# Sparse search: three eights before the branch, largest scores on GpSimd, the dropped products one slot later

### What does this kernel compute?

```python
scores = jnp.einsum('bhqd,bhkd->bhqk', Q, K) / np.sqrt(d)
k_keep = int(s * (1.0 - SPARSITY))
vals, idx = jax.lax.top_k(scores, k_keep)
sparse = jnp.zeros((n, s), scores.dtype).at[rows, idx.reshape(n, k_keep)].set(vals.reshape(n, k_keep)).reshape(b, H, s, s)
attn = jax.nn.softmax(sparse, axis=-1)
out = jnp.einsum('bhqk,bhkd->bhqd', attn, V)
```

### What does the change do?

The eights of tiles 0 to 2 are taken ahead of the branch. `largest` and its half of `stat` are computed on GpSimd, in `choose`, from the scores of the group one step earlier than before; VectorE's other half of `stat` is written in one operation, without `thr_all`, with the factor -0.5 folded into `solved` and `plain` on GpSimd. TensorE's products with the kept values and with the dropped values are split in two functions, and the second is issued in the next slot, behind the scores of that slot and before its `g_p`.

```diff
         LAG = 1
+        AHEAD = 3
         HALF = 64 + ROWS
-        OLD, NEW = 42, 11
+        OLD, NEW = 45, 11
...
                     def choose():
 
                         wait(pool, s_cnt, COUNTS * g)
+                        for k in range(2):
+                            wait(pool, s_cf[k], TILES // 2 * g)
                         wait(pool, s_sp, g - 2)
...
                         did(pool.tensor_scalar(low[:, par, :], nt[:, par, :], 0.0, None, ALU.is_ge))
+                        at = (r - 1) % QUADS * TILES
+                        did(pool.tensor_tensor(largest[:, :], rmax[:, par, :], m.mean[:, batch(1), at:at + TILES], ALU.add))
+                        wait(pool, s_fl, g - 2)
+                        wait_own()
+                        did(pool.tensor_scalar(stat[:, par, :, :, 1].rearrange("p t i -> p i t"),
+                                               largest[:, :].rearrange("p (i t) -> p i t", t=TB), 0.0, -1.0, ALU.max, ALU.mult))
                         did(pool.tensor_scalar(ext[:, par, 0:TILES, 0], nt[:, par, :], -1.0, None, ALU.mult))
...
-                        did(pool.tensor_tensor(solved[:, par, :], sel[:, :], ok_v[:, 0:1].to_broadcast([P, TILES]), ALU.mult))
-                        wait_own()
-                        did(pool.tensor_scalar(plain[:, par, :], solved[:, par, :], -1.0, 1.0, ALU.mult, ALU.add))
-                        wait_own()
-                        did(pool.tensor_tensor(fail[:, par, :], wide[:, :], plain[:, par, :], ALU.mult), s_cfin)
+                        did(pool.tensor_tensor(picked[:, :], sel[:, :], ok_v[:, 0:1].to_broadcast([P, TILES]), ALU.mult))
+                        wait_own()
+                        did(pool.tensor_scalar(solved[:, par, :], picked[:, :], -0.5, None, ALU.mult))
+                        did(pool.tensor_scalar(plain[:, par, :], picked[:, :], 0.5, -0.5, ALU.mult, ALU.add))
+                        wait_own()
+                        did(pool.tensor_tensor(fail[:, par, :], wide[:, :], picked[:, :], ALU.subtract), s_cfin)
...
-                    def values(ch, back):
+                    def kept_values(ch, back):
...
                             pe.matmul(u_p[0][COL * i:COL * i + COL, :], vq[:, qr, ch, i, :], w[:, ch % 2, i, :],
                                       start=(ch == 0), stop=(ch == TB - 1))
+
+                    def dropped_values(ch, back):
+
+                        qr = (r - back) % 2
                         for i in range(QUAD):
                             mm = pe.matmul(u_p[1][COL * i:COL * i + COL, :], vpq[:, qr, ch, i, :], drop[:, ch % 2, i, :],
                                            start=(ch == 0), stop=(ch == TB - 1))
...
+                        if s == LAG + 3 and ends(g):
+                            dropped_values(TB - 1, 4)
+                        if s:
+                            back, k = late(s - 1)
+                            if keys(g, back) and k % QUAD == 2 and k >= QUAD:
+                                dropped_values(k // QUAD - 1, back)
                         if s == LAG + 2 and ends(g):
-                            values(TB - 1, 4)
+                            kept_values(TB - 1, 4)
...
                             if i == 2 and ch >= 1:
-                                values(ch - 1, back)
+                                kept_values(ch - 1, back)
...
                         for _ in range(FINALS[s]):
-                            eight(tile)
+                            if tile >= AHEAD:
+                                eight(g, q, tile)
...
                         released(dve, g, "flag")
-                        wait_own()
                         for k in range(2):
                             wait(dve, s_cf[k], TILES // 2 * (g - 1))
-                        at = (r - 2) % QUADS * TILES
-                        did(dve.tensor_tensor(largest[:, :], rmax[:, q, :], m.mean[:, batch(2), at:at + TILES], ALU.add))
-                        wait_own()
                         wait(dve, s_flag, g - 1)
...
                         dve.max(ext[:, q, TILES, 1:9], score_v[:, :]).then_inc(s_fin, 1)
+                        for j in range(AHEAD):
+                            eight(g, q, j)
                         any_flag = dve.value_load(flags[0:1, 0:1], min_val=0, max_val=2 * P)
...
-                        did(dve.scalar_tensor_tensor(thr_all[:, :], solved[:, q, :], thr[:, TILES:], thr_plain[:, :], ALU.mult, ALU.add))
-                        wait_own()
                         st, sr = stat[:, q, :, :, :], stat_rest[:, :, :, :]
+                        by_head = lambda x: x.rearrange("p (i t) -> p i t", t=TB)
                         wait(dve, s_fl, g - 3)
-                        dve.tensor_scalar(stat[:, q, :, :, 0].rearrange("p t i -> p i t"), thr_all[:, :].rearrange("p (i t) -> p i t", t=TB),
-                                          -0.5, None, ALU.mult).then_inc(s_sel, 1)
-                        dve.tensor_scalar(stat[:, q, :, :, 1].rearrange("p t i -> p i t"), largest[:, :].rearrange("p (i t) -> p i t", t=TB),
-                                          0.0, -1.0, ALU.max, ALU.mult).then_inc(s_sel, 1)
-                        n[0] += 2
+                        did(dve.scalar_tensor_tensor(stat[:, q, :, :, 0].rearrange("p t i -> p i t"), by_head(solved[:, q, :]), thr[:, TILES:],
+                                                     by_head(thr_plain[:, :]), ALU.mult, ALU.add))
```

More of the change, by code:

```diff
@@ L911, in search_attention @@
         thr_plain = sb("thr_plain", [P, TILES])
-        thr_all = sb("thr_all", [P, TILES])
         largest = sb("largest", [P, TILES])
@@ L1384, in copy, with eight @@
                                       accum_out=rmax[:, p, j:j + 1]).then_inc(s_cf[j % 2], 1)
+                def eight(g, q, j):
+                    wait(dve, s_wk, TILES * (g - 2) + j + 1)
+                    carry()
+                    dve.max(ext[:, q, j, 1:9], work[:, j % 8, :]).then_inc(s_fin, 1)
                 def middle(g, r, batch, general):
@@ L1391, in middle @@
                     base = (TILES + 1) * (g - 2)
[L1393 to L1397, removed]
                     def take_out(j):
@@ L1490, in wait_own @@
                         def wait_own():
-                            wait(dve, s_sel, 11 * (g - 2) + n[0])
+                            wait(dve, s_sel, 8 * (g - 2) + n[0])
                         o = used(dve, g, "flag")
```

### Where does the old version spend its time?

How to read it: one execution, slowest core, us unless ns; L and a number is a source line. 1 busy time by engine, 2 the same in 40 slices (tenths; PEclk the granted TensorE clock), 3 DMA queues, 4 the chain that set the end, 5 groups by cost and what they waited for, 6 DMA issues and landing times. The chain is left out here.

```text
span 3786.9 us, 66963 instructions
## 1 busy us (share of the span) xinstructions
PE 2863.0 (76%) x16367; PEld 1178.5 (31%) x16367; DVE 2358.1 (62%) x5178; ACT 2118.6 (56%) x4614; POOL 1160.6 (31%) x2620
## 2 busy tenths in 40 slices
PE   6888877997734775777777778777777747888878
PEld 4665655775510111111111111111111421222234
DVE  3454553334536777777787777778776425777745
ACT  2444432332358775778777787777773223666620
POOL 0000000001017664666656666665663010000000
PEclk8888888998655665655555655665566655999987
DMA  2000000000731100000100100100100062111100
GB/s 55 2 2 2 2 2 23 1 0 4 227 116 30 31 26 22 26 24 27 31 21 26 31 20 26 31 26 21 31 22 16 1 195 68 50 49 42 45 9 23
DMA packets 132826, 133.44 MB, mean 35 GB/s; under 512 B 16872, under 2 KB 115464, under 8 KB 132432
## 3 DMA queue, kind: packets, MB, share of 16 engines
q1 hardware_dynamic: 132432, 129.49, 11.9%
HBM read 73.73 MB, written 54.53 MB: 34 GB/s over the span
## 5 line engine op out<-in xcount | busy, mean ns | idle before, releaser
L1333 ACT ACTIVATE se_junk<-se_score,se_nt 128x512 bf16<-128x512 f32 x1024 | 725.9, 713 | 111.9 <-DVE se_score L1383 54.3
L1088 POOL TENSOR_TENSOR se_work<-se_side,se_score 128x512 f32<-128x512 bf16 x512 | 588.5, 1164 | 228.7 <-DVE se_ext L1397 189.6
L1353 ACT ACTIVATE se_w<-se_h_p 128x512 f32<-128x512 f32 x512 | 300.9, 588 | 396.0 <-PE se_h_p L1282 395.6
L1272 PE MATMUL se_g_p<-se_stack_q,se_stack_k 54*128 54x512 bf16 x512 | 289.0, 564 | 304.0 <-DVE se_drop L1467 299.3
L1467 DVE TENSOR_SCALAR se_drop<-se_g_p 128x512 bf16<-128x512 f32 x512 | 352.3, 688 | 162.3 <-PE se_g_p L1272 156.5
L1383 DVE TENSOR_SCALAR_CACHE_REDUCE se_score<-se_cb 128x512 f32<-128x512 f32 x512 | 346.9, 679 | 161.6 <-PE se_cb L1253 154.2
L1397 DVE MAX8 se_ext<-se_work 128x8 f32<-128x512 f32 x512 | 351.2, 687 | 96.7 <-issue 96.7
L1787 DVE TENSOR_REDUCE dn_stat<-dn_s_p 128x1 f32<-128x512 f32 x512 | 324.4, 684 | 132.9 <-PE dn_s_p L1729 129.6
L1337 ACT ACTIVATE se_side<-se_score,se_level 128x512 bf16<-128x512 f32 x512 | 362.4, 713 | 3.5 <-POOL se_level L1110 2.5
L1281 PE MATMUL se_h_p<-se_drop,se_neg_i 128*128 128x512 bf16 x512 | 291.3, 569 | 63.7 <-ACT se_w L1353 62.9
L1767 ACT ACTIVATE dn_e<-dn_h_p 128x1024 f32<-128x1024 f32 x256 | 252.5, 1023 | 149.8 <-PE dn_h_p L1720 146.4
(11 more groups left out here) (346 smaller groups left out, 4949.3 us busy)
## 6 DMA issues: line engine op xcount, KB each, us to landing
parts<-ps_part SPq DMA_DIRECT2D x144, 128.0 KB, 2.3
se_stack_k<-parts SPq DMA_DIRECT2D x128, 96.0 KB, 2.6
parts<-pd_part SPq DMA_DIRECT2D x96, 128.0 KB, 2.4
v_store<-ps_v SPq DMA_DIRECT2D x8, 1024.0 KB, 4.5
se_vq<-v_store SPq DMA_DIRECT2D x32, 256.0 KB, 2.7
v_store<-pd_v SPq DMA_DIRECT2D x8, 1024.0 KB, 4.9
dn_vq<-v_store SPq DMA_DIRECT2D x32, 256.0 KB, 2.6
se_score_q<-parts SPq DMA_DIRECT2D x64, 96.0 KB, 2.3
```

Source lines behind the costliest of these rows:

```text
L1088: pool.tensor_tensor(work[:, j % 8, :], side[:, j, :], score[:, (r - back) % 2, j, :], ALU.mult).then_inc(s_wk, 1)
L1272: pe.matmul(g_p[:, :], stack_k[rows_of(i, STAT), q, SIDE_MASK, i // 2, at], stack_q[rows_of(i, STAT), q, i // 2, :], start=True, stop=True ...
L1333: act.activation(junk[:, n % 2, :], score[:, p, col, :], ACT.Sign, bias=nt[:, p, col:col + 1], accum_out=cs[:, p, rnd, col:col + 1]).then_ ...
L1353: act.activation(w[:, ch % 2, i, :], h_p[:, :], ACT.Exp).then_inc(s_exp, 1)
```

### How long did it take before?

| what | value |
|---|---|
| median of 3 runs | 3785.1 us (3782.34 to 3807.63) |
| profiled execution | 3788.73 us, span 3786.9 us |
| PE busy | 2863.0 us (76%) |
| DVE busy | 2358.1 us (62%) |
| ACT busy | 2118.6 us (56%) |
| POOL busy | 1160.6 us (31%) |
| one group of the search, 1996.9 to 2052.5 us | PE 42.53, DVE 42.67, ACT 43.95, POOL 35.19 us busy, granted TensorE clock 0.62 |

### What did the forecast say?

No engine was full; VectorE alone set the pace at two places. Of 1.1 + 1.5 + 2.1 = 4.7 us a group, about 4.0 (129 us) was usable; two thirds, some 85 us, gave 3700 us, range 3640 to 3765.

### Faster or slower?

The kernel now needs 1.3% less time.

The changed kernel takes 3738.8 us (median; 3727.79 to 3760.15), against 3784.68 us for the kernel before beside it: a ratio of 0.9873 with a 95% interval of 0.9823 to 0.9922, 46 us less. Of its profiled execution the span is 3734.8 us.

The account below looks back on a forecast made before the run.

Parts of the forecast that it names:

- the three savings that the sum counted: Time off VectorE at the thresholds, the largest scores and the three eights: 1.1 + 1.5 + 2.1 = 4.7 us a group.
- the one on the largest scores: Before the branch: VectorE loses the 1.17 us of the largest scores and the 0.29 us wait behind them.
- The saving at the thresholds: At the thresholds' statistics: VectorE loses the 1.08 us joined threshold and a small operation, up to 1.1 us a group.
- VectorE alone set the pace at both: TensorE waits for VectorE alone: 3.61 us at the thresholds' statistics, 2.94 us at the largest scores, extra eight and branch.
- The saving of the three eights: Three eights of 0.69 us go before the branch, leaving VectorE three fewer in the next slots: up to 2.1 us.
- the branch would run under them: At the branch: its 2.97 us idle could overlap the three eights of 0.69 us, or they delay it.
- took off a third for it: Between the two places VectorE waits for TensorE's scores, so two thirds of 129 us arrive, some 85 us.
- GpSimd's closing chain becomes one step shorter: On GpSimd: two small operations more, with 20 us of slack a group, but a closing chain one step shorter.
- the way to a slower kernel that was named: No overlap at the branch, counts delayed, threshold saving eaten: 3795 us; slower by over 1% had chance 0.07.
- GpSimd's longer choice delaying the counts by about 1 us a group: Part of the slower case: GpSimd's longer choice makes the counts about 1 us later in each group.

### Why the prediction came out right in direction and nearly twice too large

The kernel became faster, by 46 us; forecast were 85 us off, to 3700 us, with a range of 3640 to 3765 us that holds the measured 3738.8 us. Of the three savings that the sum counted, the one on the largest scores arrived nearly in full, and the other two hardly.

**The main cause is the operation on the largest scores, moved from VectorE to GpSimd.** With that part of the change alone (and the statistics in one operation, as in the change) the kernel took 3743.1 us, 44 us less than before. That operation stood between the reading of the flags and the branch, where each next step waits for VectorE: TensorE's next product waits for the first mask behind the branch. The way from the flags to the extra tile's eight fell from 2.01 us to 0.72 us in each group, or 1.29 us x 32 = 41 us. That is most of the 1.45 us a group that this part brought alone; 0.20 us of the rest came at the thresholds. The sum had 1.46 us for it, close to what came.

The reason that it came is another than the row's length. Over all groups (minimum, median, maximum ns), in the kernel before:

```profile
L1501 DVE TENSOR_TENSOR se_largest<-se_rmax,mean x32: 405/1166/1174, 1152.9 to 2881.8; 128x16 f32<-128x16 f32 x32
```

The operation needs 0.4 us at most, and the rest was a wait: in every one of the 32 groups it ends about 0.03 us behind the end of one of GpSimd's multiplications, whether it took 405 or 1174 ns. What stands in its place in the changed kernel does not take over that wait. The extra tile's eight runs beside a multiplication of GpSimd in all 32 groups there and takes 694 to 697 ns, as it did before.

**The saving at the thresholds, 1.1 us, was mis-sized: about 0.1 us arrived.** The forecast took the 1.08 us of the removed operation as its own cost. It too was waiting for GpSimd, but there the operation behind it waits as well. In the kernel before, GpSimd and VectorE at that place (timeline: start us, us, operation):

```profile
2037.37 3.40 POOL L1088 TENSOR_TENSOR se_work<-se_side,se_score 128x512 f32<-128x512 bf16 x3
2037.72 0.84 DVE L1527 TENSOR_TENSOR se_thr_plain<-se_thr,se_plain 128x16 f32<-128x16 f32 x1
...
2039.72 1.09 DVE L1533 TENSOR_SCALAR se_stat<-se_thr_all 128x16 f32<-128x16 f32 x1
2040.72 0.17 DVE L1535 TENSOR_SCALAR se_stat<-se_largest 128x16 f32<-128x16 f32 x1
...
2040.92 0.20 DVE L1542 CAST se_stat_part<-se_stat 128x32 bf16<-128x32 f32 x1
```

And in the changed kernel, GpSimd alone:

```profile
2001.93 3.40 POOL L1088 TENSOR_TENSOR se_work<-se_side,se_score 128x512 f32<-128x512 bf16 x3
2005.42 0.26 POOL L1095 TENSOR_SCALAR se_err<-se_cs 128x8 f32<-128x8 f32 x1
```

Three small operations of VectorE end with the three multiplications of GpSimd (1.12 us apart), and the fourth is short, before and after. With one of the slow ones removed, the cast behind it takes its turn. Over all groups, that cast in the kernel before and then in the changed one (minimum, median, maximum ns):

```profile
L1542 DVE CAST se_stat_part<-se_stat x32: 195/197/1030, 1188.5 to 2912.8; 128x32 bf16<-128x32 f32 x32
```

```profile
L1556 DVE CAST se_stat_part<-se_stat x32: 196/1091/1099, 1179.7 to 2847.0; 128x32 bf16<-128x32 f32 x32
```

The same operation went from 197 to 1091 ns in the median. In the changed kernel it runs beside a multiplication of GpSimd in 30 groups and takes 968 to 1099 ns; in the last two, where GpSimd has none left, it takes 196 and 198 ns. In the kernel before it runs beside one in a single group, and there alone it takes 1030 ns. From `thr_plain`, the first of these small operations, to the next mask it is 3.86 us before and 3.76 us after. No run moved GpSimd's multiplications away, so this is read from the two traces and not tried. The forecast had VectorE alone set the pace at both places; at both, its small operations waited for GpSimd. The Trainium skill, page "SBUF — State Buffer", section "Who interferes with whom", states that VectorE and GpSimd share a pair of ports as an exclusive lock, for VectorE's operations with two inputs in SBUF or in a two-port mode, which casts can enter, and that the loser waits for the whole instruction. The traces agree: 1.1 us for operations whose minimum is about 0.2 us.

**The saving of the three eights, 2.1 us, was the larger miss: by themselves they brought 0.17 us a group.** With the eights put ahead of the branch and nothing else, the kernel took 3775.6 us against 3787.1 us, and 5 us less by the trace. That the branch would run under them was right in part: in a group of that kernel 2.07 us of idle time are left of 2.97 us, while 1.86 us of eights were put in front. But two eights stand before the first mask that were not there before, and it comes hardly sooner (5.24 us behind the start of the extra tile's eight, 5.37 us before). What VectorE wins is that it has less to do in the slots behind. There it doesn't decide: from the first mask to the thresholds a group took 34.34 us with two eights fewer in those slots and 34.35 us with them. Adding work shows the same: with 2.5 us more on VectorE in each group, in slots 4, 6, 8 and 10 (the eights came from slots 1 to 3), the changed kernel took 3731.6 us, no more than the 3738.8 us without it, and by the trace a group grew by 0.28 us only. An engine that takes 80 us more in and passes on 9 us by the trace gives next to nothing back when half as much (two eights, 1.2 us a group) is taken off. The forecast spoke of VectorE waiting for TensorE's scores in those slots and took off a third for it; it should have taken nearly all.

**What sets those slots stays open.** It is not one engine's work alone. With most of the dropped products left out (1.2 us a group of TensorE's time) the changed kernel became 4 us shorter, 0.07 us a group. Work of 2.29 us a group added to ScalarE cost 0.80 us a group. TensorE, VectorE and ScalarE each were busy for 27.7 to 29.6 us of the 33.9 us between the first mask and the thresholds, worked out from the timelines of the changed kernel; a ring of short waits among the three would fit, but no run isolates it.

**The dropped products one slot later were worth more than the forecast, whose sum had no term for them:** with this part alone the kernel took 3774.6 us, 0.40 us a group less, nearly all of it between the first mask and the thresholds (34.35 to 33.99 us). The three parts sum to 2.02 us a group by the traces, 1.45 + 0.17 + 0.40, where the whole change brought 1.76 us.

The forecast also held that GpSimd's closing chain becomes one step shorter. It became longer: from the end of `ok_v` to the end of `fail`, for which TensorE's product of the flags waits, it takes 1.45 us instead of 1.20 us (medians, worked out from the two traces), as four operations stand there now and three before.

Of the way to a slower kernel that was named, two parts came: the first mask came no sooner behind the extra tile's eight, and the saving at the thresholds was eaten. The third, GpSimd's longer choice delaying the counts by about 1 us a group, showed no such cost: with the work moved to GpSimd alone each group became 1.45 us shorter.

### What carries over to other kernels?

A duration in a row is the cost of an operation only if it is near the minimum of that operation in the trace: a small one of 1.1 us with a minimum of 0.2 us is a wait. Whether taking it away pays depends on the next operation. A cast behind it took over the wait, 197 ns becoming 1091 ns, and an eight did not, 695 ns before and after. Work taken off an engine pays where the others wait for that engine, not where it is merely busy; adding work there and finding that nothing changes is a cheap test. What was moved in front of the branch here filled a part of its idle time, but the chain behind the branch began no earlier.

### What did the runs show of the hardware that was not expected?

The order of TensorE's products changed its clock. The granted clock and busy time of the search, in the kernel before, then with the dropped products moved alone, then in the changed kernel (stretch and its length in us; busy us of each engine with the number of instructions; clock; DMA share; GB/s):

```profile
1250.00:2750.00 1500.00, 1116.31 (x3656) 252.90 (x3649) 1148.34 (x2519) 1146.86 (x3049) 921.36 (x2118) 0.59 0.09 26
```

```profile
1250.00:2750.00 1500.00, 1188.54 (x3692) 254.29 (x3688) 1165.59 (x2550) 1161.00 (x3075) 929.58 (x2138) 0.54 0.09 26
```

```profile
1250.00:2750.00 1500.00, 1199.02 (x3731) 265.01 (x3792) 1163.32 (x2533) 1194.17 (x3169) 974.03 (x2280) 0.53 0.10 27
```

The mean lies between the level of 1.2 GHz (0.5) and that of 2.4 GHz (1.0). It fell from 0.59 to 0.54 by the order alone, and TensorE's busy time rose from 1116 to 1189 us in the same stretch; with the part on GpSimd alone the clock stayed at 0.58. Over the whole kernel it was 0.682 to 0.694 in ten executions with the dropped products moved alone, against 0.701 to 0.718 in 19 of the kernel before. The kernel with the lower clock still became 12 us faster; whether it would have gained more at the higher clock, no run shows.

VectorE's sequencer reads the flag while the eights in front of it are still to run. In the changed kernel (minimum, median, maximum ns; first and last start):

```profile
L1527 DVEq TENSOR_LOAD <-se_flags x32: 302/310/552, 1146.1 to 2820.5; - x32
```

It starts 0.4 to 0.5 us behind the start of the extra tile's eight (1145.7 and 2820.0 us), with that eight and three more, 1.86 us, not yet done. From the start of the extra eight to the first operation behind the branch it takes 4.31 us with the three eights and 3.67 us without them in the groups shown, and 4.44 and 3.78 us in the median of the groups. The Trainium skill, page "Advanced Engine Details and Errata", section "Engine Queue Depths", gives VectorE a queue of 8 instructions; the trace agrees in that at least three were queued when the load ran.
